# Products kept in the picks' PSUM banks, and dense features as three stacked fp32r terms, in a DLRM tower with a two-layer CIN

**Profile.** The page is one execution under the profiler, slowest core; times in us unless marked ns, Lnnn a source line. Parts: engine busy times, 40 slices in busy tenths (PEclk is TensorE's granted clock), DMA queues, the critical chain, the costliest instruction groups (busy, mean ns, idle before and its releaser), DMA issues.

```text
span 475.5 us, 7231 instructions
## 1 busy us (share of the span) xinstructions
PE 436.7 (92%) x2568; PEld 294.6 (62%) x2568; DVE 318.8 (67%) x522; ACT 233.6 (49%) x458; POOL 325.1 (68%) x324
## 2 busy tenths in 40 slices
PE   4349778999889999999999998999999999999997
PEld 1025435665566766666676765676667666766696
DVE  2366877877856888588866886488866878588400
ACT  1224544554455556455555555355555555455422
POOL 5777777777777777777777777777777777750000
PEclk9757998999989999999999999799999999999999
DMA  4221222200000000000000000000000000000000
GB/s 145 61 61 31 50 47 52 59 7 7 7 6 9 6 7 6 8 8 7 7 6 8 7 6 8 6 8 6 8 7 7 7 7 8 7 5 2 0 1 0
DMA packets 17651, 8.42 MB, mean 18 GB/s; under 512 B 6568, under 2 KB 16944, under 8 KB 17616
## 3 DMA queue, kind: packets, MB, share of 16 engines
q0 software_dynamic: 10240, 2.58, 6.3%
q1 hardware_dynamic: 7376, 5.39, 3.8%
HBM read 7.94 MB, written 0.00 MB: 17 GB/s over the span
## 4 chain that ended last, share of the span: by engine, by line
POOL 47%; PE 37%; issue 14%; DMA 1%; ACT 0%; DVE 0%; POOLq 0%
POOL emb L310 47%; PE l_ps L392 8%; PE x_ps L346 4%; PE prod_ps L376 4%; PE x_ps L341 3%; PE z_ps L324 2%; PE x_ps L343 2%; PE x_ps L342 2%; PE l_ps L418 1%; PE l_ps L413 1%; PE x_ps L353 1%; PE z_ps L413 1%; PE prod_ps L362 1%; PE z_ps L418 1%; PE l_ps L409 1%
## 5 line engine op out<-in xcount | busy, mean ns | idle before, releaser
L310 POOL DMA_INDIRECT emb<-in_tables,rows_at x320 | 324.9, 1015 | 99.9 <-issue 97.2
L661 DVE TENSOR_TENSOR products<-z_ps,first 128x512 f32<-128x512 f32 x224 | 150.2, 682 | 58.6 <-PE z_ps L324 51.7
L676 DVE TENSOR_TENSOR low<-products,high 128x512 fp32r<-128x512 f32 x128 | 87.7, 685 | 20.3 <-ACT high L535 17.6
L535 ACT CAST high<-products 128x512 fp32r<-128x512 f32 x128 | 78.0, 618 | 33.2 <-DVE products L661 33.2
L392 PEld LDWEIGHTS l_ps<-prod,w_sb 128*128 128x128 f32 x624 | 76.3, 191 | 22.0 <-issue 22.0
L392 PE MATMUL l_ps<-prod,w_sb 128*128 128x128 f32 x624 | 84.7, 282 | 0.0
L346 PE MATMUL x_ps<-products,ws_a 128*128 128x512 f32 x128 | 66.9, 605 | 0.0
L376 PE MATMUL prod_ps<-xb,x1t 64*128 64x160 f32 x512 | 53.2, 327 | 9.3 <-ACT prod L556 7.8
L341 PE MATMUL x_ps<-high,ws_h 128*128 128x512 f32 x128 | 61.6, 481 | 0.0
L556 ACT COPY prod<-prod_ps 128x640 f32<-128x640 f32 x64 | 44.2, 691 | 27.4 <-PE prod_ps L376 27.4
L376 PEld LDWEIGHTS prod_ps<-xb,x1t 64*128 64x128 f32 x512 | 37.4, 189 | 24.5 <-ACT prod L556 11.0
(11 more groups left out here) (56 smaller groups left out, 388.9 us busy)
## 6 DMA issues: line engine op xcount, KB each, us to landing
emb<-in_tables,rows_at POOLq DMA_INDIRECT x320
w_sb<-in_w SPq DMA_DIRECT2D x3, 640.0 KB, 4.5
weights<-in_wt SPq DMA_DIRECT2D x2, 512.0 KB
w_sb<-in_w SPq DMA_DIRECT2D x1, 576.0 KB, 4.3
select_f<-in_select SPq DMA_DIRECT2D x1, 512.0 KB, 3.1
ws_a<-in_w0a SPq DMA_DIRECT2D x1, 448.0 KB, 4.4
ws_b<-in_w0b SPq DMA_DIRECT2D x1, 448.0 KB, 5.8
idx<-in_ids SPq DMA_DIRECT2D x1, 140.0 KB, 5.7
```

Source lines behind the costliest of these rows:

```text
L310: pool.indirect_dma_start(emb[0:rows, s % EMBS, j, :], None, tables, bass.IndirectOffsetOnAxis(ap=rows_at[0:rows, s, j:j + 1].bitcast(U32) ...
L535: nc.scalar.copy(high[:, i % len(SPLIT), :], products[:, n % RING, :]).then_inc(split_high, 1)
L661: nc.vector.tensor_tensor(products[:, n % RING, :].rearrange("p (b d) -> p b d", d=D), z_bank(c)[:, :].rearrange("p (d b) -> p b d", d=D), ...
L676: nc.vector.tensor_tensor(low[:, i % len(SPLIT), :], products[:, n % RING, :], high[:, i % len(SPLIT), :], ALU.subtract).then_inc(split_lo ...
```

**Timings so far.**

| | before |
|---|---|
| median of 3 runs | 476.0 us (475.83 to 478.64) |
| the profiled execution's own time | 477.6 us |
| its span | 475.5 us |
| TensorE matmul busy | 436.7 us (92%) |
| GpSimd busy | 325.1 us (68%) |
| VectorE busy | 318.8 us (67%) |
| ScalarE busy | 233.6 us (49%) |
| mean granted TensorE clock | 0.961 of full |

**Task.**

```python
e = jnp.stack([tbl_0[ids[:, 0]], ..., tbl_38[ids[:, 38]]], axis=1)      # (1024, 39, 16)
def _cin(inputs, weights):                                              # W0: (39*39, 128), W1: (39*128, 128)
    X0 = inputs; Xi = inputs; res = []
    for W in weights:
        z = jnp.einsum('bmd,bnd->bdmn', X0, Xi)
        z = z.reshape(z.shape[0], z.shape[1], M0 * Xi.shape[1])
        Xi = jnp.einsum('bdp,po->bod', z, W)
        res.append(Xi)
    return jnp.sum(jnp.concatenate(res, axis=1), axis=-1)               # (1024, 256)
h = jnp.concatenate([z, dense_ctx], axis=1)                             # (1024, 256 + 16)
h = jnp.maximum(h @ W_top1 + b_top1, 0.0)                               # 512
h = jnp.maximum(h @ W_top2 + b_top2, 0.0)                               # 256
y = h @ W_top3
```

**Change tried.** Products of chunks 0 to 4 are written over the picked factors, into the same PSUM bank; ScalarE's rounding and VectorE's subtraction read them there. Only chunks 5 and 6 still go to SBUF, two tiles each. A bank becomes free for the next pick when its remainder has been taken, where before it was free when the product was made. ScalarE's rounding of the next step's chunks 0 and 1 moves ahead of `end_fill(s, 6)`. The dense features and their weights are loaded three times stacked in 96 rows (16 of each 32 are zero); rows are rounded to fp32r or replaced by remainders, so that one fp32r matmul over 96 rows sums high x high, high x remainder and remainder x high, in place of one fp32 matmul over 16 rows.

```diff
+FULL_AT = 5
-RING = 7
+TERMS = 3
-        dense_sb = sb("dense_sb", [P, BATCH])
+        dense_f = sb("dense_f", [TERMS * 32, BATCH])
+        dense_r = sb("dense_r", [TERMS * 32, BATCH], F32R)
+        wtd_f = sb("wtd_f", [TERMS * 32, H1])
+        wtd_r = sb("wtd_r", [TERMS * 32, H1], F32R)
-        products = sb("products", [P, RING, COLS])
+        products = sb("products", [P, 2, CHUNKS - FULL_AT, COLS])
+        def by_batch(columns):
+            return columns.rearrange("p (b d) -> p b d", d=D)
+        def product(c):
+            return z_bank(c)[:, :].rearrange("p (d b) -> p b d", d=D)
 # SyncE: loads, ahead of the weights
+            sp.dma_start(dense_f[:, :], dense).then_inc(dense_loaded, 16)
+            sp.dma_start(wtd_f[:, :], wt1d).then_inc(dense_loaded, 16)
 # TensorE
-            def wait_made(s, c):
-                pe.wait_ge(made, CHUNKS * s + c + 1)
+            def wait_free(s, c):
+                if c == SMALL_AT:
+                    pe.wait_ge(small_low, s + 1)
+                elif c in SPLIT:
+                    pe.wait_ge(split_low, split_count(CHUNKS * s + c) + 1)
+                else:
+                    pe.wait_ge(made, CHUNKS * s + c + 1)
-                    last = nc.tensor.matmul(x1_ps[:, :], ws_a[:, c, :], products[:, n % RING, :],
+                    last = nc.tensor.matmul(x1_ps[:, :], ws_a[:, c, :], products[:, s % 2, c - FULL_AT, :],
-                    nc.tensor.matmul(bank_ps, weights[0:ND, WTD_AT + i * P:WTD_AT + (i + 1) * P],
-                                     dense_sb[0:ND, batch], start=True, stop=False)
+                    nc.tensor.matmul(bank_ps, wtd_r[:, i * P:(i + 1) * P], dense_r[:, batch], start=True, stop=False)
-                wait_made(s, 0)
+                pe.wait_ge(first_ready, s + 1)
+                wait_free(s, 0)
                 pick(s, 3)
                 pick(s, 4)
...
-                wait_made(s, 2)
+                wait_free(s, 1)
+                wait_free(s, 2)
                 pick(s, 5)
                 pick(s, 6)
...
-                    wait_made(s, 5)
+                    wait_free(s, 3)
                     pick_first(s + 1)
+                    wait_free(s, 4)
+                    wait_free(s, 5)
                     pick(s + 1, 0)
                     pick(s + 1, 1)
...
-                    wait_made(s, 6)
+                    wait_free(s, 6)
                     pick(s + 1, 2)
 # ScalarE
-                    nc.scalar.copy(small[:, s % 2, :], products[:, n % RING, :]).then_inc(small_high, 1)
+                    nc.scalar.copy(by_batch(small[:, s % 2, :]), product(c)).then_inc(small_high, 1)
-                    nc.scalar.copy(high[:, i % len(SPLIT), :], products[:, n % RING, :]).then_inc(split_high, 1)
+                    nc.scalar.copy(by_batch(high[:, i % len(SPLIT), :]), product(c)).then_inc(split_high, 1)
+            act.wait_ge(dense_loaded, 32)
+            nc.scalar.copy(dense_r[:, :], dense_f[:, :]).then_inc(dense_high, 1)
+            nc.scalar.copy(wtd_r[:, :], wtd_f[:, :]).then_inc(dense_high, 1)
             part_high(0)
...
-                end_fill(s, 6)
                 if s + 1 < STEPS:
                     round_high(s + 1, 0)
                     round_high(s + 1, 1)
+                end_fill(s, 6)
 # VectorE
-                if n >= RING:
-                    dve.wait_ge(used, n - RING + 1)
-                nc.vector.tensor_tensor(products[:, n % RING, :].rearrange("p (b d) -> p b d", d=D),
-                                        z_bank(c)[:, :].rearrange("p (d b) -> p b d", d=D),
-                                        first[:, s % 2, :].rearrange("p (b d) -> p b d", d=D),
-                                        ALU.mult).then_inc(made, 1)
+                if c < FULL_AT:
+                    to = product(c)
+                else:
+                    if s >= 2:
+                        dve.wait_ge(used, n - 2 * CHUNKS + 1)
+                    to = by_batch(products[:, s % 2, c - FULL_AT, :])
+                nc.vector.tensor_tensor(to, product(c), by_batch(first[:, s % 2, :]), ALU.mult).then_inc(made, 1)
-                    nc.vector.tensor_tensor(small[at, s % 2, :], products[at, n % RING, :], small[at, s % 2, :],
+                    nc.vector.tensor_tensor(by_batch(small[at, s % 2, :]), product(c)[at], by_batch(small[at, s % 2, :]),
                                             ALU.subtract).then_inc(small_low, 1)
-                    nc.vector.tensor_tensor(low[:, i % len(SPLIT), :], products[:, n % RING, :], high[:, i % len(SPLIT), :],
+                    nc.vector.tensor_tensor(by_batch(low[:, i % len(SPLIT), :]), product(c), by_batch(high[:, i % len(SPLIT), :]),
                                             ALU.subtract).then_inc(split_low, 1)
+            dve.wait_ge(dense_high, 2)
+            nc.vector.tensor_tensor(dense_r[64:96, :], dense_f[64:96, :], dense_r[64:96, :], ALU.subtract).then_inc(dense_ready, 1)
+            nc.vector.tensor_tensor(wtd_r[32:64, :], wtd_f[32:64, :], wtd_r[32:64, :], ALU.subtract).then_inc(dense_ready, 1)
             part_rest(0)
```

More of the change, by code:

```diff
@@ L55 @@
 WT2_AT = 2 * H1
-WTD_AT = WT2_AT + H1 // P * H2
-WEIGHTS = WTD_AT + H1
+WEIGHTS = WT2_AT + H1 // P * H2
+TERMS = 3
 MLP1, MLP2 = H1 // P, H2 // P
@@ L204, in build @@
         weights_loaded = sem("weights_loaded")
+        dense_loaded = sem("dense_loaded")
+        dense_high = sem("dense_high")
+        dense_ready = sem("dense_ready")
         zeroed = sem("zeroed")
@@ L237, in build @@
         W1_LOADS, W1_FIELDS = 4, 10
-        WEIGHT_LOADS = 7
+        WEIGHT_LOADS = 5
         def split_count(n):
@@ L283, in _ @@
             sp.wait_ge(hi_ready, W1_LOADS + 2)
-            sp.dma_start(weights[:, WT2_AT:WTD_AT].rearrange("p (c h) -> p c h", h=H2),
+            sp.dma_start(weights[:, WT2_AT:WEIGHTS].rearrange("p (c h) -> p c h", h=H2),
                          wt2.rearrange("(c p) h -> p c h", p=P)).then_inc(weights_loaded, 16)
-            sp.dma_start(weights[0:ND, WTD_AT:WEIGHTS], wt1d).then_inc(weights_loaded, 16)
             sp.dma_start(wt3_sb[:, :], wt3).then_inc(weights_loaded, 16)
@@ L289, in _ @@
             sp.dma_start(b2_sb[:, :], b2).then_inc(weights_loaded, 16)
-            sp.dma_start(dense_sb[0:ND, :], dense).then_inc(weights_loaded, 16)
             for u in range(len(TOPS)):
@@ L401, in top_layers @@
                     pe.wait_ge(weights_loaded, 16 * WEIGHT_LOADS)
+                    pe.wait_ge(dense_ready, 2)
                     pe.wait_ge(outs_ready, TOPS[u][0][-1] + 1)
@@ L759, with in_terms @@
             w0b[row, c] = w0[p, m]
+    def in_terms(a):
+        return np.tile(np.concatenate([a, np.zeros((32 - ND, a.shape[1]), np.float32)]), (TERMS, 1))
     wt1 = np.asarray(inputs["W_top1"])
@@ L763 @@
     args = [given("ids", ids), given("tables", np.concatenate(tables)),
-            given("dense", np.asarray(inputs["dense_ctx"]).T),
+            given("dense", in_terms(np.asarray(inputs["dense_ctx"]).T)),
             given("w0a", w0a), given("w0b", w0b), given("w1", inputs["L0_rec_W1"]),
-            given("wt1", wt1[:2 * NO]), given("wt1d", wt1[2 * NO:]), given("wt2", inputs["W_top2"]),
+            given("wt1", wt1[:2 * NO]), given("wt1d", in_terms(wt1[2 * NO:])), given("wt2", inputs["W_top2"]),
             given("wt3", np.asarray(inputs["W_top3"]).reshape(H2 // P, P).T),
```

**Outcome.** Faster: a run takes 3.5% less time than it did.

The kernel after takes 459.6 us (median, 459.0 to 459.9), against 476.5 us measured beside it; the ratio is 0.965, with a 95% interval of 0.960 to 0.969. The profiled execution's span went from 475.5 to 457.2 us, and the mean granted TensorE clock from 0.961 to 0.974.

A forecast was written before the change was run, and what follows sets the result against it. The prediction took GpSimd's gathers to pace the early steps and about TensorE the later ones; 476 - 5 (early steps) - 5.8 (dense matmuls in the loop) - 1.9 (behind it) gave about 463 us, range 454 to 473.

The forecast's parts named there:

- Why a subtraction slows a gather: GpSimd's gathers: if subtractions reading PSUM spare them, the mean falls from 1.015 towards 0.95 us, about 20 us of GpSimd.
- The early steps: Some nine early steps, going at the gathers' pace: 0.6 us saved in each, 5 us of the end.
- The dense matmul: TensorE's dense blocks: one fp32r matmul needs half of 0.48 us; 5.8 us for 24 in the loop, up to 1.9 behind.
- The term that was too small: Steps after the early ones: TensorE bounds, and most of the rest of the gathers' 20 us becomes slack.
- The way to a slower kernel: VectorE writes PSUM more slowly, or longer waits cost TensorE 0.5 us x 31 or more; about 485 us; slower: 0.10.
- The prediction's other case: Only the gathers stay as they are: GpSimd still paces and the time is about 473 us.

**Why the prediction was right, and which term was too small.**

The main cause is the pace of GpSimd's gathers. The kernel before issued 320 of them back to back, each 1.015 us with 0.30 us between, and TensorE, seemingly the full engine at 92% busy, was held up behind them: ScalarE stood before buffers that had not come in nine of the steps 0 to 9 and again in steps 20 and 21, in the kernel after only in steps 0 to 5. With the products kept in PSUM a gather took 0.951 us; with them back in SBUF and all else of the change kept, it took 1.017 us and the time was 474.0 us against 459.6. With the products in PSUM as the only change the time was 467.6 us. And with one gather in ten left out of the kernel before, it fell from 476.0 to 459.2 us. The rest of the gain is TensorE's saving in the dense matmuls, which shows once the gathers are quick (8.0 us, below).

**Why a subtraction slows a gather.** The prediction read this from a pair of rows: a gather beside a subtraction of two SBUF tiles took 1.32 us, one beside a product that reads PSUM and SBUF 0.94 us. It holds over the whole trace: 110 gathers that began beside a VectorE operation with two SBUF inputs took 1.15 us, the other 210 took 0.943 us. The more of the subtraction was left when the gather began, the longer the gather: 1.00 us (23 gathers) with 0.1 to 0.2 us left, 1.25 us (38) with 0.4 to 0.5 us left; in the kernel after, 14 gathers that began with 0.4 to 0.5 us of a subtraction left took 0.94 us. Reading one input from PSUM, in the 160 subtractions of the run (five a step), removed nearly all meetings with two SBUF inputs (16 left), at no cost to the subtraction (0.685 and 0.686 us). The prediction said 0.06 us x 320, about 20 us of GpSimd; it was 0.064 x 320 = 20.5 us. The Trainium skill, "SBUF — State Buffer", section "Who interferes with whom", has a rule for this: a VectorE instruction with two SBUF inputs contends with a GpSimd instruction that reads SBUF, and one with at most one SBUF input, outside the two-port modes, does not; by that rule the subtractions stop slowing the gathers when they read PSUM, and the trace agrees (1.15 us against 0.94 us).

**The early steps.** Predicted were 5 us over the first nine steps, since those wait for gathers; the trace shows 5.8 us (step 9 starts at 130.2 us, 136.0 before).

**The dense matmul.** Predicted were 0.24 us for each of 24 blocks in the loop, 5.8 us, and up to 1.9 us for 8 behind it. From the first matmul of a dense block to the next one, behind the loop, it was 0.41 us before (448.74 to 449.15) and 0.14 us after, as these rows of TensorE's timeline show, two before and two after (start us, length us):

```profile
448.74 0.48 PE L409 MATMUL z_ps<-dense_sb,weights 16*128 16x128 f32 x2
449.15 0.71 PE L413 MATMUL z_ps<-outs,weights 128*128 128x128 f32 x4
...
433.80 0.31 PE L430 MATMUL z_ps<-dense_r,wtd_r 96*128 96x128 f32 x1
433.94 0.66 PE L433 MATMUL z_ps<-outs,weights 128*128 128x128 f32 x4
```

In the loop, four steps that hold four such blocks shrank from 51.97 us (steps 26 to 30 before) to 51.09 us, 0.22 us a block; behind it the part from step 31 to the end shrank from 46.9 to 44.8 us. The size was right. But alone this saving is nearly lost: with the dense terms alone the kernel took 474.9 us, 1.1 us less than before, because TensorE then waits longer for the same gathers (5.7 us in three waits between 150 and 420 us, against one of 1.3 us before). On top of quick gathers it is worth 8.0 us (467.6 to 459.6). The parts give 8.4 and 1.1 us alone and 16.9 us together: each relieves an engine that hides the other's gain.

**The term that was too small.** The prediction held that after the early steps TensorE bounds, and that quicker gathers there turn into slack. But steps 9 to 31 took 292.6 us before and 287.0 us with the products in PSUM alone, or with nine gathers a step in place of ten, which leave TensorE's matmuls as they were: 5.6 us that the sum lacked. The time came out 3.4 us under the predicted 463; the profiled executions lie a little further apart (18.3 us) than the medians (16.9 us): 5.8 us before step 9, 10.4 us in steps 9 to 31 and 2.1 us behind.

The prediction had read the middle from one window in which TensorE was busy for 40.0 of 40 us, and not set the two engines' paces side by side: forty gathers at 1.015 + 0.30 us are 52.6 us, and TensorE needs 52.0 us for the same four steps. So GpSimd was the slower one in the middle too, and a lead only put the next wait off. From the end of a step's last gather to ScalarE's cast of it there were 5.0 us at step 10, 4.6 at step 14, 3.0 at step 18 and 1.4 at steps 20 and 21, where ScalarE waited; in the kernel after the lead grows, from 2.0 us at step 10 to 6.6 us at step 31. A stretch of the trace of the kernel before shows the wait (start us, length us):

```profile
293.55 0.71 PE L413 MATMUL l_ps<-outs,weights 128*128 128x128 f32 x4
...
294.79 0.46 ACT L509 CAST parts<-emb 128x160 bf16<-128x160 f32 x1 [1.63 <-DMA emb<-in_tables,rows_at]
...
295.74 0.37 ACT L573 ACTIVATE h<-l_ps,b_sb 128x128 f32<-128x128 f32 x1
...
296.25 0.47 PE L409 MATMUL l_ps<-dense_sb,weights 16*128 16x128 f32 x2 [1.29 <-ACT h L573]
...
296.65 1.22 PE L413 MATMUL l_ps<-outs,weights 128*128 128x128 f32 x4
```

ScalarE stands 1.63 us before a gathered buffer, so the activation that it runs afterwards is late, so TensorE stands 1.29 us; and then the same four matmuls take 1.22 us in place of 0.71. These windows of that trace give the granted clock, the first figure after the five engines:

```profile
285.00:293.00 8.00, 8.00 (x46) 4.91 (x44) 6.04 (x10) 4.46 (x9) 6.17 (x7) 1.00 0.08 9
293.00:300.00 7.00, 5.71 (x27) 4.21 (x26) 4.12 (x8) 3.26 (x8) 5.25 (x6) 0.76 0.06 6
...
299.00:302.00 3.00, 3.00 (x12) 2.54 (x11) 1.17 (x2) 0.69 (x1) 2.39 (x3) 0.50 0.11 8
...
300.00:312.00 12.00, 12.00 (x64) 8.55 (x64) 4.89 (x9) 4.35 (x10) 9.18 (x10) 0.86 0.07 7
```

The clock falls from 1.00 to its lower level (0.50, between 299 and 302 us) for part of the stretch from 293 to 312 us, and TensorE looks fully busy at the end of it, at a lower speed. Steps 20 and 21 took 31.3 us here, and the two like them four steps later 27.7 us. So the late gather cost the wait and slow matmuls behind it. In the kernel after, the clock stays at 1.00 from 100 us to 420 us in every window of 40 us.

**The way to a slower kernel.** The feared costs, a slower write to PSUM or a wait of 0.5 us in each of 31 steps, did not come. (Their stated price does not add up: 31 x 0.5 us on top of 476 us is 491.5 us, not 485.) VectorE writes the product to PSUM in 0.697 us against 0.682 us to SBUF. The longer waits of the picks add up to 5.5 us on TensorE, by the list of its waits after:

```profile
PE z_ps L338 <- DVE small L699: 3.7, 5, 1.9
...
PE z_ps L338 <- DVE low L704: 1.8, 1, 1.8
```

(us in all, times, longest us), and all six lie before 150 us, mostly in steps that wait for gathers anyway. Four steps of TensorE take 52.0 us with the products in PSUM alone, as before. The prediction's other case, gathers that stay as they are and a time of about 473 us, was nearly met by the kernel after with its products back in SBUF (474.0 us).

What is open: with the products in PSUM alone the profiled execution started step 9 at 133.1 us, 2.9 us later than the kernel after, though no top layer had run until step 8; its clock was 0.87 between 60 and 100 us against 0.91. Why that stretch was longer there was not tried, and no experiment moved ScalarE's rounding alone.

**What to carry to other kernels.**

An engine that is back to back but not "busy" can set the pace: count its issue gaps (here 1.015 + 0.30 us, ten times a step, 13.2 us), and compare that cadence with the step (13.0 us of TensorE's work on average). A window in which another engine is full does not settle it: follow the lead of the gathers over many steps, or read the chain that ended last. Where GpSimd gathers all the time, let VectorE's two-input operations read one input from PSUM. When two engines run at almost the same pace, a saving on either alone shows little; change both, or measure each with the other relieved.

**What the runs showed of the hardware.**

The interference was one-sided: gathers that began beside a VectorE operation with two SBUF inputs, nearly always a subtraction, took 1.15 us on average in place of 0.94, but a subtraction that began while a gather ran took 0.685 us (93 of them in the timeline before, the longest 0.694 us), as long as one that began between two gathers (0.686 us, 35). The Trainium skill, "SBUF — State Buffer", section "SBUF: two separate sides", says that whichever of the two starts first holds the shared ports for its whole instruction and the other blocks fully; no subtraction here shows such a block by a gather, and the measurement decides. Whether a gather uses the ports for only a part of its record was not tried.

TensorE's clock fell to its lower level in the middle of a busy kernel after single waits behind a late gather: before, after the 1.29 us at 295 us (0.50 from 299 to 302 us), and with the dense terms alone after 1.94 us at 188 us (0.66 on average from 190 to 195 us). Not every such wait cost it: with the dense terms alone the clock stayed at 1.00 after 1.92 us at 398 us. In the kernel after and with nine gathers a step it was 1.00 in every window of 40 us from 100 to 420 us, without such waits. That the fall comes with late gathers is seen from these runs side by side, not from a run that changed only the clock; why one wait cost it and another did not is open.
